# A graph network kernel: TensorE fetches six columns of each turn in the first pass too

**Trace summary.** How to read it: one execution, slowest core, us unless ns; L and a number is a source line. 1 busy time by engine, 2 the same in 40 slices (tenths; PEclk the granted TensorE clock), 3 DMA queues, 4 the chain that set the end, 5 groups by cost and what they waited for, 6 DMA issues and landing times. The chain is left out here.

```text
span 16730.0 us, 278214 instructions
## 1 busy us (share of the span) xinstructions
PE 9710.6 (58%) x105124; PEld 9407.3 (56%) x105124; DVE 8393.1 (50%) x10877; ACT 3635.8 (22%) x3618; POOL 12506.3 (75%) x12808
## 2 busy tenths in 40 slices
PE   1000000000033698888886698888885698888884
PEld 1000000000011698888885698888885698888884
DVE  2697878888886343333333343333332333333334
ACT  0121111111186222222221121211111121111111
POOL 5777777777787777777777777777777777777776
PEclk9999999999999999999997799999997799999997
DMA  9565656565685577777774577777774577777774
GB/s 312 182 247 203 223 205 220 206 218 206 218 298 209 159 237 224 224 223 224 223 224 143 165 237 224 224 225 224 223 225 136 173 237 223 225 224 223 224 223 134
DMA packets 1000711, 3595.56 MB, mean 215 GB/s; under 512 B 290224, under 2 KB 316017, under 8 KB 999073
## 3 DMA queue, kind: packets, MB, share of 16 engines
q1 hardware_dynamic: 544272, 2829.58, 48.0%
q0 software_dynamic: 401440, 423.38, 12.8%
q10 hardware_dynamic: 54000, 326.42, 5.0%
HBM read 2349.40 MB, written 1229.02 MB: 214 GB/s over the span
## 5 line engine op out<-in xcount | busy, mean ns | idle before, releaser
L567 POOL DMA_INDIRECT rows<-table,ring_ids x11450 | 10810.6, 944 | 3519.9 <-issue 3479.0
L957 PE MATMUL banks<-T,z 128*128 128x198 bf16 x51450 | 4635.5, 250 | 229.7 <-DVE rows L1383 228.1
L957 PEld LDWEIGHTS banks<-T,z 128*128 128x128 fp8e4 x51450 | 4519.3, 98 | 266.4 <-issue 255.8
L957 PE MATMUL banks<-T,ein 128*128 128x198 bf16 x25725 | 2460.8, 257 | 955.7 <-DVE rows L1383 732.6
L957 PEld LDWEIGHTS banks<-T,ein 128*128 128x128 fp8e4 x25725 | 2345.8, 101 | 1021.5 <-issue 994.9
L924 PE MATMUL banks<-stat,ones 128*128 128x128 f32 x2 | 0.8, 501 | 4442.4 <-DVEq L1191 4442.4
L924 PEld LDWEIGHTS banks<-stat,ones 128*128 128x128 f32 x2 | 0.5, 314 | 4442.8 <-DVEq L1191 4442.8
L1386 DVE TENSOR_TENSOR logit<-rows,alpha_e 128x50 f32<-128x50 f32 x375 | 91.5, 244 | 4564.0 <-DMA rows<-table,ring_ids 4558.1
L957 PE MATMUL banks<-T,keep_z 128*128 128x198 bf16 x25725 | 2322.7, 249 | 0.0
L957 PEld LDWEIGHTS banks<-T,keep_z 128*128 128x128 fp8e4 x25725 | 2241.9, 97 | 0.0
L1154 DVE TENSOR_TENSOR T<-banks,query 128x6272 fp8e4<-128x6272 f32 x300 | 1993.3, 6686 | 41.7 <-issue 41.7
(11 more groups left out here) (260 smaller groups left out, 6768.8 us busy)
## 6 DMA issues: line engine op xcount, KB each, us to landing
z<-hot_m SPq DMA_DIRECT2D x600, 784.0 KB
z<-hot SPq DMA_DIRECT2D x450, 784.0 KB
sums<-stage_rows ACTq DMA_DIRECT2D x375, 850.0 KB
hot_m<-T SPq DMA_DIRECT2D x200, 1568.0 KB, 7.5
hot<-T SPq DMA_DIRECT2D x300, 784.0 KB, 3.4
ein<-hot_m SPq DMA_DIRECT2D x300, 784.0 KB
keep_z<-hot_m SPq DMA_DIRECT2D x300, 784.0 KB
rows<-table,ring_ids POOLq DMA_INDIRECT x11450
```

The source lines that it names most:

```text
L567: return pool.indirect_dma_start(out=out_, out_offset=None, in_=table_, in_offset=at(col))
L957: last = nc.tensor.matmul(picked[n % 3].rearrange("p t r -> p (t r)"), hot_in[k][:, i, :], T3[:, h * HALF + i, :], start=(h + i == 0), sto ...
```

**Starting point.**

| | us |
|---|---|
| time before, median of 3 runs (16763.99 to 16769.72) | 16766.89 |
| profiled execution, its own time | 16731.78 |
| its span | 16730.0 |
| GpSimd busy | 12506.3 (75%) |
| TensorE matmul busy | 9710.6 (58%) |
| VectorE busy | 8393.1 (50%) |
| ScalarE busy | 3635.8 (22%) |
| 2000 to 3000 us: TensorE, VectorE, ScalarE, GpSimd busy | 0.00, 817.21, 178.02, 756.47 |

**Reference program.**

```python
# edge convolution
h = jnp.concatenate([x_i, x_j - x_i], axis=-1)      # x_i = feature[dst], x_j = feature[src]
m = h @ W.T + b
mu, var = jnp.mean(m, axis=0), jnp.var(m, axis=0)   # over all edges
m = (m - mu) * jax.lax.rsqrt(var + BN_EPS) * gamma + beta
m = jnp.where(m >= 0, m, LRELU_SLOPE * m)
agg = jax.ops.segment_sum(m, dst, num_segments=N_NODES)
# three attention layers
e = jax.nn.leaky_relu(al_s[src] + al_d[dst], negative_slope=NEG_SLOPE)
ex = jnp.exp(e - jax.ops.segment_max(e, dst, num_segments=n)[dst])
alpha = ex / jax.ops.segment_sum(ex, dst, num_segments=n)[dst]
out = jax.ops.segment_sum(xs[src] * alpha[:, :, None], dst, num_segments=n)
```

**Change tried.** In the first pass TensorE fetches the six compared columns of each turn, and GpSimd 119 columns instead of 125. VectorE writes a column's one-hot halves into two buffers of their own, TensorE multiplies them from there while they are stored to DRAM, and VectorE adds the three parts from PSUM into the slot. The compares of a slot move one slot ahead; the two of the very first slot stand before the pass. For this the table is loaded back and split into three bf16 parts before the first pass, between the zero fills of `conv_dst`. To free PSUM, the factors of the destination scan (the mask, the same for all 64 features) fill a quarter (one bank), and the scan is done in four parts that all read it. `keep_z` and `stage_rows`, whose space is used in the pass, get their contents after it.

```diff
 # SyncE, before the pass
+            def two_fills(it):
                 held(zero_filled[0], 16 * (FILLED + it))
                 zero_fill(FILLED + 1 + 2 * it, 0)
                 held(zero_filled[1], 16 * (it + 1))
                 zero_fill(FILLED + 2 + 2 * it, 1)
+            sp.wait_ge(X_free, 1)
+            with sp.Fori(0, PAIRS) as it:
+                for k in range(2):
+                    load_split(0, it, k)
+                two_fills(it)
+            two_fills(LATE - 1)
...
             sp.wait_ge(ids_turned, 16 * NC)
+            sp.dma_start(hid[:, 0:COMPARED[0] * P], hot_ids[0:COMPARED[0], :].rearrange("n p -> (n p)").partition_broadcast(P))\
+                .then_inc(hid_loaded, 16)
+            for g in range(COMPARED[0]):
+                store_made(g)
             load_hid(0)
             load_ein(0)
 # GpSimd
-            edge_turn(conv_gathered, 0, 0)
+            edge_turn(conv_gathered, 0, 0, COMPARED)
...
             with pool.Fori(2, ITER) as it:
-                edge_turn(conv_gathered, 0, it, settled=True)
+                edge_turn(conv_gathered, 0, it, COMPARED, settled=True)
                 mark_columns(it - 1)
 # ScalarE
+            split_table(0)
...
-                nc.scalar.copy(FP3[:, 0:C, 1:J1], keep[:, None, bass.ds(c * J, J)].to_broadcast([P, C, J]))
+                nc.scalar.copy(FQ3[:, :, 1:J1], keep[:, None, bass.ds(c * J, J)].to_broadcast([P, QC, J]))
 # TensorE
+            def pick_compared(it):
+                for n in range(NC):
+                    g = it * NC + n
+                    pe.wait_ge(pe_taken, g + 1)
+                    pe.sem_inc(pe_turn, 1)
+                    for h in range(2):
+                        pe.wait_ge(hot_made, 2 * g + h + 1)
+                        pe.sem_inc(pe_turn, 1)
+                        for i in range(HALF):
+                            last = nc.tensor.matmul(picked[n % 3].rearrange("p t r -> p (t r)"), made_hot[h][:, i, :],
+                                                    T3[:, h * HALF + i, :], start=(h + i == 0), stop=(h == 1 and i == HALF - 1))
+                        last.then_inc(made_read[h], 1)
 # VectorE
+            def take_column(b, n, taken_after):
+                here = slot_rows[:, b, PE_COLS[n][1], 0:TW]
+                bank = picked[taken_after % 3]
+                v.tensor_copy(low[n], bank[:, 2, :])
+                dve.drain()
+                v.tensor_tensor(low[n], bank[:, 1, :], low[n], ALU.add)
+                dve.drain()
+                v.tensor_tensor(here, bank[:, 0, :], low[n], ALU.add).then_inc(pe_taken, 1)
...
                 for h in range(2):
-                    dve.wait_ge(hot_stored[h], 16 * (it * NC + n + 1))
+                    dve.wait_ge(hot_stored[h], 16 * (g + 1))
                     dve.sem_inc(dve_turn, 1)
+                    dve.wait_ge(made_read[h], g + 1)
+                    dve.sem_inc(dve_turn, 1)
...
+            split_table(0)
+            dve.wait_ge(hid_loaded, 16)
+            dve.sem_inc(dve_turn, 1)
+            for g in range(COMPARED[0]):
+                compare_sources(g, g, g == COMPARED[0] - 1)
...
-                    v.tensor_tensor_scan(SP_, FP[:, 0:C * J1], X[:, 0:C * J1], 0.0, ALU.mult, ALU.add)\
-                        .then_inc(X_free, 1)
+                    for q in range(4):
+                        part_of = slice(q * QC * J1, (q + 1) * QC * J1)
+                        done = v.tensor_tensor_scan(SP_[:, part_of], FQ, X[:, part_of], 0.0, ALU.mult, ALU.add)
+                    done.then_inc(X_free, 1)
                     dve.drain()
-                    dve.wait_ge(conv_gathered[b], ONE_STEP * (it + 1))
+                    for i in range(COMPARED[b]):
+                        n = sum(COMPARED[:b]) + i
+                        dve.wait_ge(made_read[1], it * NC + n + 2)
+                        dve.sem_inc(dve_turn, 1)
+                        take_column(b, [at for at, _ in enumerate(PE_COLS) if PE_COLS[at] == (b, J - 1 - i)][0], n)
+                    dve.drain()
+                    dve.wait_ge(conv_gathered[b], (ONE_STEP - 16 * COMPARED[b]) * (it + 1))
...
-                    for n in range(sum(COMPARED[:b]), sum(COMPARED[:b + 1])):
-                        compare_sources(it, n)
+                    if not (last and b == SLOTS - 1):
+                        first = sum(COMPARED[:b + 1])
+                        for n in range(first, first + COMPARED[(b + 1) % SLOTS]):
+                            compare_sources(it * NC + n, n - COMPARED[0], n - COMPARED[0] == NC - 1)
```

More of the change, by code:

```diff
@@ L189, in build @@
         src_in = spare[:, 2 * EPP:3 * EPP].bitcast(i32)
-        hid = spare[:, EPP:EPP + NC * P].bitcast(i32)
+        idle_rows = stage_rows[:, :, :].rearrange("p j r -> p (j r)")
+        hid = idle_rows[:, 0:NC * P].bitcast(i32)
+        BLANK = P * 2 * HB // 4 // P // 8
+        blank = idle_rows[:, NC * P:NC * P + BLANK]
         GB = EPP + NC * P
-        made = [spare[:, GB + h * (HB // 4):GB + (h + 1) * (HB // 4)] for h in range(2)]
+        made = [keep_z[:, :, :].rearrange("p c j -> p (c j)").bitcast(f32)[:, 0:HB // 4], S[:, 0:HB // 4]]
+        made_hot = [t.bitcast(f8).rearrange("p (i e) -> p i e", e=P) for t in made]
         steps, step_i = spare[:, GB:GB + P], spare[:, GB + P:GB + 2 * P].bitcast(i32)
         mark_at = spare[:, 3 * EPP:3 * EPP + ITER * NM].bitcast(i32).rearrange("p (i m) -> p i m", m=NM)
-        blank = spare[:, GB + 2 * (HB // 4):GB + 3 * (HB // 4)]
         dst_i = rows[:, 0:EPP].bitcast(i32)
@@ L244, in build @@
         FP3 = FP.rearrange("p (c j) -> p c j", j=J1)
-        SP_ = banks[:, 4 * BANK:4 * BANK + C * J1]
-        ids_ps = banks[:, 7 * BANK + 128:7 * BANK + 128 + P]
+        QC = C // 4
+        FQ = banks[:, 0:QC * J1]
+        FQ3 = FQ.rearrange("p (c j) -> p c j", j=J1)
+        SP_ = banks[:, BANK:BANK + C * J1]
+        ids_ps = banks[:, 4 * BANK + 256:4 * BANK + 256 + P]
         picked = [banks[:, k * BANK:k * BANK + 3 * TW].rearrange("p (t r) -> p t r", r=TW) for k in (5, 6, 7)]
@@ L265, in build @@
         hot_made = sem("hot_made")
+        made_read = [sem(f"made_read{h}") for h in range(2)]
         hot_stored = [sem(f"hot_stored{h}") for h in range(2)]
@@ L360, in _ @@
             sp.sem_inc(sums_free, 2)
-            sp.sem_inc(hid_free, 1)
             sp.sem_inc(lows, 2)
@@ L366, in _ @@
                 sp.sem_inc(hot_stored[h], 16)
+                sp.sem_inc(made_read[h], 1)
                 for k in range(h, HOLDERS, 2):
@@ L405, in _ @@
             zero_fill(FILLED, 1)
-            with sp.Fori(0, LATE) as it:
+            def two_fills(it):
                 held(zero_filled[0], 16 * (FILLED + it))
@@ L410, in _, with load_split @@
                 zero_fill(FILLED + 2 + 2 * it, 1)
+            def load_split(layer, it, k):
+                held(split_free[k], layer * PAIRS + it + 1)
+                sp.dma_start(node4[k], table_p[:, bass.ds((2 * it + k) * GN, GN), :]).then_inc(split_loaded[k], 16)
+            sp.wait_ge(X_free, 1)
[4 more added lines that the diff above has]
+            two_fills(LATE - 1)
             def load_terms(it, k):
@@ L434, in load_ein, with load_hid, store_made, conv_turn @@
                 sp.dma_start(ein[:, :], convd_p[:, bass.ds(c * (J * C), J * C)]).then_inc(ein_loaded, 16)
-            def load_hid(it):
+            def load_hid(it, count=NC):
                 held(hid_free, it + 1)
-                sp.dma_start(hid, hot_ids[bass.ds(it * NC, NC), :].rearrange("n p -> (n p)").partition_broadcast(P))\
+                sp.dma_start(hid[:, 0:count * P],
+                             hot_ids[bass.ds(it * NC + COMPARED[0], count), :].rearrange("n p -> (n p)").partition_broadcast(P))\
                     .then_inc(hid_loaded, 16)
-            def conv_turn(it, last):
-                n = m = 0
+            def store_made(g):
+                for h in range(2):
+                    held(hot_made, 2 * g + h + 1)
+                    sp.dma_start(hot[bass.ds(2 * g + h, 1), :, :].rearrange("a p n -> (a p) n"), made[h]).then_inc(hot_stored[h], 16)
+            def conv_turn(it, last, following=NC):
+                n, m = COMPARED[0], 0
                 for b in range(SLOTS):
@@ L452, in conv_turn @@
                         sp.dma_start(marked_columns[m][bass.ds(it, 1), :, :].rearrange("a p n -> p (a n)")
-                                     .rearrange("p (h n) -> p h n", h=2),
-                                     blank[:, None, :].to_broadcast([P, 2, HB // 4])).then_inc(blanked, 16)
+                                     .rearrange("p (h n) -> p h n", n=BLANK),
+                                     blank[:, None, :].to_broadcast([P, 8, BLANK])).then_inc(blanked, 16)
                         m += 1
[L456 to L461, removed]
+                    if not (last and b == SLOTS - 1):
+                        for _ in range(COMPARED[(b + 1) % SLOTS]):
+                            store_made(it * NC + n)
+                            n += 1
```

(115 more changed lines are left out.)

**After the run.** The edit saved 0.89% of the run time.

| | before | after |
|---|---|---|
| time, median | 16767.38 us | 16618.49 us |
| ratio, 95% interval | | 0.9911 [0.9896, 0.9927] |
| span of the profiled execution | 16730.0 us | 16615.7 us |

What follows compares the result with a forecast made beforehand. GpSimd's gathers were taken to bound the first pass, before and after; -176 + 10 + 32 - 8.5 - 18 + 3 = -157 us, so 16,610 us. Predicted 16,612 us, range 16,570 to 16,690 us.

Steps and rivals of the forecast that it cites:

- gathers off the path: First pass: 6 gathers fewer per turn, 7.5 us; about 141 fewer on the path, -176 us.
- table split into three parts among the zero fills of `conv_dst`: Before the first pass: splitting the table among the zero fills makes the start later by about 10 us.
- two compares before the first chunk, and the later load: Start of first pass: two compares ahead of the first chunk, terms' load waiting for their stores, +32 us.
- stall of GpSimd at the second chunk: Start of first pass: the stall of 8.5 us at the second chunk goes, -8.5 us.
- last turn of VectorE: End of first pass: the last turn has two compares less but the takes more, -18 us.
- mask rebuilt after the pass: After the first pass: the rebuilt bf16 mask adds 3 us.
- VectorE's turn: First pass: grows from 141 to 152 to 158 us, still below GpSimd's new 158.8 us.
- columns' waits for TensorE: First pass: VectorE waits 0.5 to 2 us for TensorE's second half in each of five chunks.
- four scans: First pass, VectorE: four scans in place of one add about 1.5 us a turn.
- TensorE stays at the low clock: First pass: matmuls take twice 4.4 us, VectorE's turn of about 171 us bounds, 16,890 us; slower in all 0.06.
- slow start: Second half of a column: TensorE's matmuls take 6.0 us, not 4.4, where the burst begins slow after 2 us idle.
- GpSimd and not VectorE is the bound: First pass: GpSimd's new turn of 158.8 us stays above VectorE's 152 to 158 us.

**Why the prediction was right.**

The forecast was 16,612 us, and 16,618.49 us were measured, 148.9 us less than before; 155 us less had been forecast. The terms of the forecast add up to 157.5 us, about 16,610 us, 2 us from the 16,612 us stated.

The main cause is that GpSimd issues fewer gathers. It bounds the first pass at one indirect DMA per 1.25 us, waiting for nothing, and six fewer of them take 7.5 us from each of its turns of five chunks (166.3 us before, 159.2 and 158.9 us in two traces after). On the stretch where GpSimd sets the pace, from its first refill of a slot to VectorE's last wait for it, the traces have 3098 indirect DMAs before and 2957 after: 141 fewer, as forecast, 176 us at 1.2487 us each. With the six gathers put back and all else of the change kept, the kernel took 16769.19 us, 33.0 us more than the kernel before beside it. With the six gathers left out of the kernel before and nothing put in their place, it took 16563.21 us, 173.0 us less. The shared bank of the scan's factors alone gave 1.4 us, which is nothing.

Term by term:

| step of the forecast | forecast | measured |
|---|---|---|
| gathers off the path | -176 us | 141 fewer, -176 us; -173 us (left out alone, where a stall of GpSimd grew by 2.6 us); -178 to -182 us (put back) |
| table split into three parts among the zero fills of `conv_dst` | +10 us | +19.7 us |
| two compares before the first chunk, and the later load | +32 us | +34.1 us |
| stall of GpSimd at the second chunk | -8.5 us | gone, -8.5 us |
| last turn of VectorE | -18 us | -20.1 us |
| mask rebuilt after the pass | +3 us | +5.2 us |

The terms but the first add up to +30.4 us as measured, for +18.5 us forecast, and the kernel with the gathers put back confirms the sum: it took 33.0 us more than the kernel before. They are differences of the two traces. GpSimd's first scatter of the destination terms into `conv_dst` comes at 432.56 instead of 412.88 us (19.7 us); its first gather into a slot that VectorE had to free comes at 613.51 instead of 559.75 us, 53.8 us later, and 34.1 us of that lie behind the scatter. VectorE's last turn took 121.2 instead of 141.4 us. From its end to the first fetch of the patch rows after the second pass it is 732.7 instead of 727.5 us, which is put down to the rebuilt mask; no run tried that alone.

- The step that was mis-sized is the split of the table before the pass: 19.7 us for 10. The forecast counted the work of the split and not the wait ahead of it. SyncE issues two zero fills by 150.3 us and the next only at 186.6 us, because a wait for VectorE to have cleared its buffers stands ahead of the loads of the table, and the fills come behind these; VectorE's last clear starts at 184.65 us. So the DMA engines run dry: their busy share is 0.08 from 170 to 180 us and 0.48 from 180 to 190 us, where it was 1.02 and 1.01 before, some 14 us of work. The last of the 18 fills is issued 24.5 us later than before (353.93 for 329.39 us), so an estimate of 10 us is left for the loads, what had been forecast; the reads of the ids that follow take 4 us less than before, which leaves 19.7 us at the scatter. A pair of fills then comes every 24 to 25 us with its two loads, for 20.8 us a pair before. No run took the wait away alone. In the traces of the kernels run later the first scatter comes 21 to 23 us later with the change than without it.
- VectorE's turn was forecast to grow from 141 to 152 to 158 us. It grew to 150.4 us, so the bound of 158.8 us was less near than forecast. The columns' waits for TensorE were mostly 0.68 us in four chunks of a turn, where 0.5 to 2 us in five had been allowed. The four scans took 3.77 us for the 3.63 us of one, 0.7 us a turn where 1.5 had been allowed.
- That TensorE stays at the low clock, the way to end at 16,890 us, did not happen. After 16 us of idleness it starts at a granted clock of 0.51, but that falls on a column's first half, which has a compare of 6.7 us to hide under. The second half, the only one that VectorE waits for, ran at 1.00: 49 matmuls in 4.42 us, 90 ns each, and none of the 150 second halves of the pass took longer. The forecast had put the slow start on that second half, 6.0 us for 4.4. Hiding the first half is near its limit: it took 5.8 us near 2000 us, but up to 7.24 us elsewhere; behind one of 7.17 us VectorE's wait was 1.09 us. The Trainium skill, page "TensorE: Matmul & The Clock Gate", section "Wait — 56ns, not 53.3ns?", gives N / 2.4 GHz plus about 2.5 ns from one matmul's start to the next when they run back to back at the high clock; for 198 columns that is an estimate of 85 ns. The trace's 90 ns, with a weight load for every matmul and the last one's own length in it, is close to it.
- That GpSimd and not VectorE is the bound was right, and the margin is thin now. With the destination scan of each chunk done twice, about 18 us more a turn on VectorE, the kernel before lost 21.7 us, but the changed kernel went 198 us above the kernel before, with turns of 167.9 us.

**What to carry to other kernels.**

Where one engine issues without a pause, time it per instruction, multiply by the instructions that leave its path, and check what the replacement costs on the next engine: here 7.5 us of VectorE's 24.9 us of waiting a turn went as gain and 9.5 us as VectorE's extra work, and 8 us are left. Here work placed before the loop was paid in full, the 54 us of later start, and work inside it on an engine with a margin only at the loop's two ends: with the scan done twice in the kernel before, 454 us of work cost 21.7 us. When work moves ahead of a loop, look also at what its first wait holds up: here a wait for buffers to be cleared kept zero fills back that did not need them. Take an engine's margin from turns in a steady state, not from a mean over a stretch in which it is still catching up.

**What the runs showed that was not expected.**

- The mean wait of 3.7 us a turn (48.0 us in 13) is no turn's wait. VectorE needed about eleven turns at 150.4 us to work off its late start, waiting for GpSimd in none, and then waited 7 to 8.4 us in each. In the kernel before the same took three turns of 140.9 us. The mean led two expectations astray: with the gathers put back, a wait of 11 us that was 15 to 16 us, and with the changed kernel's scans done twice, a turn of 174 us that was 167.9 us.
- The same kernel before took 16767, 16736 and 16721 us in three series of measurements, and the changed kernel 16618 and 16576 us in two. GpSimd's period per gather, 1.2516 us in the first trace of the changed kernel and 1.2491 us in its second, goes with such a difference; why the period moves is open. The difference between the two kernels measured together held to 4 us (148.9 and 145.1 us).
- A scan of 416 elements shows 1012 ns, four times that is 4.05 us, yet four in a row take 3.77 us, since their spans overlap in the records.
- The record of TensorE's granted clock shows 1.00 through long stretches without a matmul, and for the first matmuls behind 431.70 us of idleness, 49 of which took 6.02 us where 4.42 us is the time at the high clock elsewhere. So the clock is to be read from the duration of matmuls there, not from the record.
